# Attention's output projection: fp32r products of high and low parts in place of float32 products

## The chip, the core and the metric

The kernel runs on one core of one Trainium2 chip. The metric is the device time of one execution in microseconds (us).

## What is computed

Two layers, each of an attention-like or expert part and a feed-forward part, over 8 batches of 512 tokens with 256 features. The change lies in the second layer's attention: 16 heads of 64, one key and value head shared by all, a causal mask, and one extra "null" key and value. Cut to what matters:

```
q = (layernorm(x) @ Wq) in 16 heads of 64, scaled;   k, v = layernorm(x) @ Wkv
sim = q k^T + bias (16 x 512 x 512), causal and padding mask, with a null column
out = softmax(sim) v                  # 8 x 512 x 1024
out = out @ Wo                        # Wo: 1024 x 256, the product that is changed
return layernorm(out) * g_out
```

## The kernel before

The kernel has stages one after another, each a block in which five engines run programs of their own and meet at semaphores: the experts and first feed-forward part (to about 437 us of the profile), `setup_attention` (to about 457), `attention_phase` (to about 1300), and the second feed-forward part.

**Attention.** Each batch has 8 pairs of heads (`PAIRS`), each pair 4 steps, one for each block of 128 queries in the order 0, 3, 1, 2 (`ORDER`), so that a step's scores have 128, 512, 256 or 384 columns. In every step and for both heads, TensorE makes scores into `psS` (`scores`, L1187 and L1188); VectorE adds the bias and takes the extreme (`biased_max`, L1038); ScalarE takes exponentials (L900); GpSimd normalises (L844), after VectorE's `totals` have given the pair's reciprocal sums. Six steps later TensorE turns the probabilities with transposes (`turn`, L1199, head 0 first and then head 1), ScalarE copies head 0's result to `keep` (L908) and VectorE head 1's (L1066); the next `turn` of a head waits for that head's copy. Every second step TensorE multiplies the turned probabilities with the values into `psO` (`weighted`, L1210). Eight steps are thus in flight, and each engine's order of work is written out by hand in its `step`.

**The projection.** When a pair's `psO` is full, ScalarE copies it to `o_t`, first thing in the fourth step of the pair after next (`outputs_t`, L918; 128 partitions are two heads of 64, 512 columns are queries). The next overwriting `weighted` waits for this copy (`ot_ready`). TensorE projects it a pair later, in the third and fourth steps, two blocks of queries in each (`project`, L1276), accumulating over the pairs into `psW`. The operands are float32, and each product of 256 columns appears as two instructions in the profile.

**VectorE's fourth step.** Its order is `biased_max` for two heads, `null_shift` (L1046), the copy of `turned_out` (L1066), then parts of layer norms of the next or last batch that are dealt out over steps 0 to 24 of a batch, `keys_lo` (L1094 to L1104) in step 16, and such.

**High and low parts.** Elsewhere float32 operands are already split: ScalarE writes `hi` as fp32r, VectorE the difference as `lo`, and `three_products` (L34 to L36) adds hi·hi, hi·lo and lo·hi.

**Setup.** SP loads the first batch's `x1t` and more. VectorE makes the low parts of Wq and Wkv, the first layer norm, then `null_q` (L729), of which ScalarE makes `null_hi` (L686). TensorE makes the null value's projection from `w.wo` (L745). `w.wo` itself is loaded in the first stage, by `load_projections`. Attention's loop over the batches runs three times over two batches; the first and last batch stand outside it.

**Drain.** After the last pair VectorE makes the FFN weights (`quantise_ffn_weights`, L1423 and on) and then the last layer norm; the stage ends with them.

Of the kernel before, what the change touches and what calls it, by code (L numbers as in the profile page):

```python
# [6 lines left out]
F32R = mybir.dt.float32r  # L7
# [41 lines left out]
def f32(ap):  # L49
    return ap.bitcast(F32)  # L50
# [598 lines left out]
def load_projections(eng, dram, w, sem):  # L649

    eng.dma_start(w.wq_raw[:], dram.wq.rearrange("(c p) n -> p c n", p=P)).then_inc(sem.wq_in, 16)
    eng.dma_start(w.wkv_raw[:], dram.wkv.rearrange("(c p) n -> p c n", p=P)).then_inc(sem.wq_in, 16)
    eng.dma_start(w.wo[:], dram.wo.rearrange("(j p) n -> p j n", p=P)).then_inc(sem.wo_in, 16)
    eng.dma_start(w.null_k[:], dram.cond[0].partition_broadcast(P)).then_inc(sem.att_in, 16)
    for half in range(2):
        eng.dma_start(w.null_v[half * D:(half + 1) * D, :], dram.cond[1].rearrange("(d a) -> d a", a=1)
                      ).then_inc(sem.att_in, 16)
    eng.dma_start(w.null_bias[:], dram.null_bias.rearrange("(h a) -> h a", a=1)).then_inc(sem.att_in, 16)
    eng.dma_start(w.g_in[:], dram.g_in_t).then_inc(sem.att_in, 16)
    eng.dma_start(w.g_out[:], dram.g_out.partition_broadcast(P)).then_inc(sem.att_in, 16)  # L660


def setup_attention(nc, dram, w, ps, sem):

    with ExitStack() as ctx:
# [7 lines left out]
        with nc.Block() as block:  # L673
            @block.sync
            def _(sp):
                sp.dma_start(w.x1t[:], dram.x1[0].rearrange("(t p) n -> p t n", p=P)).then_inc(sem.x1_in, 16)
                sp.dma_start(w.mask[D:D + 1], dram.mask.unsqueeze(0)).then_inc(sem.mask_in, 16)
                load_bias(sp, dram, w, range(EARLY, EARLY + 2), sem)

            @block.scalar  # L680
            def _(act):
                act.wait_ge(sem.wq_in, 32)
                nc.scalar.activation(w.wq_hi[:], wq_raw[:], ACT.Copy).then_inc(sem.wqh_ready, 1)
                nc.scalar.activation(w.wkv_hi[:], wkv_raw[:], ACT.Copy).then_inc(sem.wqh_ready, 1)
                act.wait_ge(sem.null_q_ready, 1)
                nc.scalar.activation(w.null_hi[:], null_q[:].rearrange("p (c h) -> p c h", h=NH), ACT.Copy  # L686
# [25 lines left out]
            def _(dve):  # L712
# [4 lines left out]
                for half in range(2):  # L717
# [8 lines left out]
                layer_norm(nc.vector, w.x1t, w.stat, w.mean_var, w.work, w.seed, range(LN_STAGES)  # L726
                           ).then_inc(sem.ln_ready, 1)
                dve.wait_ge(sem.null_prod, 1)
                nc.vector.tensor_reduce(null_q[:], null_prod[:], X, ALU.add)  # L729
# [20 lines left out]
def attention_phase(nc, dram, w, ps, sem):  # L750
# [14 lines left out]
    with ExitStack() as ctx:  # L765
# [18 lines left out]
        pr = w.turned_p  # L784
        o_t = sb("o_t", [P, 2, S])
        out_raw = sb("out_raw", [P, TT, H])
# [26 lines left out]
        with nc.Block() as block:  # L813
# [80 lines left out]
            def _(act):  # L894
# [19 lines left out]
                def outputs_t(n, pp):  # L914
                    act.wait_ge(sem.pv_done, 2 * n + 2)
                    if not known(n, 2):
                        act.wait_ge(sem.wo_done, 2 * n - 2)
                    nc.scalar.activation(o_t[:, pp], psO[:], ACT.Copy).then_inc(sem.ot_ready, 1)  # L918

# [104 lines left out]
            def _(dve):  # L1024
# [36 lines left out]
                def turned_out(J, j, g):  # L1061
# [4 lines left out]
                    nc.vector.tensor_copy(turned_of(j, 1, 0, n), psT[:, 1, 0:n]).then_inc(sem.pb_ready, 1)  # L1066

                def null_weights_lo(b):
                    dve.wait_ge(sem.null_nh_ready, b + 1)
                    nc.vector.tensor_tensor(null_nt[NULL_ROWS[2]], psB[0:NH], f32(null_nt[0:NH]), ALU.subtract  # L1070
                                            ).then_inc(sem.null_nt_ready, 1)
# [47 lines left out]
                def step(b, i, par, behind, ahead):  # L1119
                    n = PAIRS * b + i // 4  # L1120
                    biased_max(b, i, par)
                    if i % 4 == 3:
                        null_shift(n, i // 4, par)
                    if i % 4 == 0 and (behind or i):
                        totals(n - 1, (i // 4 - 1) % PAIRS, par if i else 1 - par)
# [34 lines left out]
                for i in range(TLAG):  # L1160
                    if i == 0:
                        totals(PAIRS * B - 1, PAIRS - 1, 1)
                    _, J, j = lagged(B, i, TLAG)
                    turned_out(J, j, group(B, i, TLAG))
                    if i == PNT + 1:
                        null_weights_lo(B - 1)
                quantise_ffn_weights(dve, nc, w, sem)
                norm_out(B - 1)
# [4 lines left out]
            def _(pe):  # L1173
# [89 lines left out]
                def project(b, n, p, half):  # L1263
# [8 lines left out]
                    for i in range(2):  # L1272
                        t = 2 * half + i
                        out = psW[:, half, i * H:(i + 1) * H]
                        cols = slice(t * P, (t + 1) * P)
                        last = pe.matmul(out, o_t[:, p % 2, cols], w.wo[:, p], start=(p == 0 and i == 0), stop=False,  # L1276
                                         skip_group_check=True)
                        if p == PAIRS - 1:
# [552 lines left out]
def named_semaphores(new):  # L1831
# [83 lines left out]
    sem.null_d_ready = new("null_d_ready")  # L1915
    sem.null_p_ready = new("null_p_ready")
    sem.ot_ready = new("ot_ready")
    sem.pnt_done = new("pnt_done")
# [45 lines left out]
def build(nc, dram):  # L1964

    with ExitStack() as ctx:
# [23 lines left out]
        with ExitStack() as att:  # L1990
# [9 lines left out]
            w.wkv_raw = att_sb("w_wkv_raw", [P, HC, 2 * D])  # L2000
            w.wo = att_sb("w_wo", [P, PAIRS, H])
            with ExitStack() as moe:
# [21 lines left out]
            w.seed = att_sb("w_seed", [P, TT], I32)  # L2024
            w.bias_b = att_sb("w_bias_b", [P, NH - EARLY, SPAN])
            w.wq_hi = att_sb("w_wq_hi", [P, HC, NH * D], F32R)
            w.wq_lo = att_sb("w_wq_lo", [P, HC, NH * D], F32R)
# [76 lines left out]
```

## Time and profile before

| | |
|---|---|
| median of 3 runs | 1453.21 us (1450.84 to 1454.32) |
| the profiled execution's own time | 1449.1 us |
| its span, first to last instruction | 1447.0 us |
| mean granted TensorE clock | 0.949 of full |
| TensorE, VectorE, ScalarE, GpSimd busy | 87%, 72%, 53%, 38% |
| projection products in float32 | 512 instructions |

The profile is one execution. In its rows PE is TensorE, PEld its weight loads, DVE is VectorE, ACT ScalarE, POOL GpSimd, SP SyncE; a q behind the name is the engine's queue of instructions or DMAs. L12 is line 12 of the kernel. "[0.29 <-DVE keep L1066]" says that the engine was idle for 0.29 us before the instruction, until VectorE's instruction of line 1066 released it; "issue" is idle time for which the profile shows no such release. Times are us from the span's start unless marked ns. In a row of a stretch the busy times stand in the order PE, PEld, DVE, ACT, POOL.

### The profile page before, as it was taken

What the parts mean: (1) busy time and instruction counts of PE and PEld (TensorE: products, weight loads), DVE (VectorE), ACT (ScalarE), POOL (GpSimd) and SP (SyncE); (2) the same over time, 40 slices, a digit from 0 to 9 for tenths busy, and PEclk for the clock granted to TensorE, in tenths of its full rate; (3) what the DMA queues carried; (4) which work ended last, traced back from release to release, by engine and by line L of the source; (5) the groups of instructions that cost most, each with busy time, mean ns of one, the idle gap of its engine ahead of it and who ended that gap; (6) DMA issues with size and microseconds to landing.
All of it is one profiled execution on the core that took longest, in us unless ns stands there. A gap on an engine that the chain in (4) does not pass through costs nothing. (4 is left out here: it accounts for less than half of the span.)

```text
span 1447.0 us, 29659 instructions
## 1 busy us (share of the span) xinstructions
PE 1255.0 (87%) x8705; PEld 998.7 (69%) x8710; DVE 1035.3 (72%) x2788; ACT 763.9 (53%) x1940; POOL 553.6 (38%) x834
## 2 busy tenths in 40 slices
PE   4999989998973699999999999999999999944866
PEld 2777877787861478778777877877787788831223
DVE  5566666656555677887887888878878878763986
ACT  3223223232221466676766767666677677624853
POOL 1333323232322576445344444454454545510014
PEclk9999999999985799999999999999999999976987
DMA  6233212210204400001000010010010000202115
GB/s 231 63 128 103 74 51 80 102 72 15 88 15 135 163 15 2 2 2 31 2 19 16 2 31 2 1 32 2 2 31 2 6 12 1 76 14 64 58 56 176
DMA packets 51039, 71.52 MB, mean 49 GB/s; under 512 B 4497, under 2 KB 43665, under 8 KB 48850
## 3 DMA queue, kind: packets, MB, share of 16 engines
q1 hardware_dynamic: 50338, 69.60, 14.4%
q8 instruction: 69, 1.13, 0.3%
q14 instruction: 72, 0.59, 0.1%
q10 hardware_dynamic: 560, 0.20, 0.1%
HBM read 57.07 MB, written 12.72 MB: 48 GB/s over the span
## 5 line engine op out<-in xcount | busy, mean ns | idle before, releaser
L844 POOL TENSOR_SCALAR scores<-scores,att_rinv 128x128 f32<-128x128 f32 (+3 forms) x512 | 264.2, 532 | 195.9 <-DVE att_rinv L1056 195.9
L900 ACT ACTIVATE scores<-scores,att_top 128x128 f32<-128x128 f32 (+3 forms) x512 | 281.6, 553 | 78.5 <-DVE att_top L1038 78.1
L1038 DVE CUSTOM_DVE_ANT_0 scores<-ps_y,w_bias_b,null_s 128x128 f32<-128x128 f32 x448 | 229.6, 547 | 85.3 <-PE ps_y L1188 78.9
L261 POOL TENSOR_TENSOR act_w<-act_g,wide_w 128x512 f32<-128x512 f32 x64 | 105.6, 1649 | 279.7 <-DVE act_g L379 274.1
L1187 PE MATMUL ps_y<-k_hh,q_hl 128*128 128x256 f32 (+2 forms) x512 | 190.6, 381 | 14.8 <-DVE att_top L1038 7.4
L908 ACT ACTIVATE keep<-ps_up 128x128 f32<-128x128 f32 (+3 forms) x256 | 111.9, 437 | 167.7 <-PE ps_up L1199 163.8
L1199 PE MATMUL ps_up<-ident,scores 128*128 128x128 f32 x1280 | 190.6, 274 | 9.9 <-DVE keep L1066 9.2
L208 ACT ACTIVATE hid_hi<-hid 128x512 fp32r<-128x512 f32 x80 | 50.5, 631 | 241.8 <-DVE hid L397 241.7
L1199 PEld LDWEIGHTS ps_up<-ident,scores 128*128 128x128 f32 x1280 | 150.7, 140 | 31.1 <-issue 13.0
L1210 PE MATMUL ps_a<-keep,w_val 128*64 128x128 f32 x2560 | 171.0, 281 | 0.7 <-DVE keep L1066 0.7
L851 POOL TENSOR_SCALAR w_q_hm<-q_hl 64x512 fp32r<-64x512 f32 x128 | 76.6, 611 | 227.9 <-ACT q_hl L923 227.9
L1188 PE MATMUL ps_y<-w_k_lm,w_q_hm 128*128 128x256 f32 (+2 forms) x512 | 163.3, 327 | 0.0
L1210 PEld LDWEIGHTS ps_a<-keep,w_val 128*64 128x64 f32 x2560 | 139.7, 138 | 21.5 <-issue 18.5
L1276 PE MATMUL ps_gate<-w_wo,o_t 128*128 128x256 f32 x512 | 139.7, 392 | 0.0
L1066 DVE COPY keep<-ps_up 128x128 f32<-128x128 f32 (+3 forms) x256 | 125.3, 489 | 10.1 <-PE ps_up L1199 5.4
L1187 PEld LDWEIGHTS ps_y<-k_hh,q_hl 128*128 128x128 f32 x512 | 97.6, 191 | 47.5 <-issue 22.2
L34 PE MATMUL ps_y<-w_down_hi,hid_hi 128*128 128x256 f32 x320 | 92.7, 290 | 26.2 <-DVE y L360 18.7
L379 DVE TENSOR_TENSOR act_g<-ps_gate,leak 128x512 f32<-128x512 f32 x80 | 55.3, 692 | 80.4 <-ACT leak L202 80.4
L1188 PEld LDWEIGHTS ps_y<-w_k_lm,w_q_hm 128*128 128x128 f32 x512 | 97.9, 191 | 7.8
L1276 PEld LDWEIGHTS ps_gate<-w_wo,o_t 128*128 128x128 f32 x512 | 86.1, 190 | 17.1 <-issue 10.8
L900 ACT ACTIVATION_READ_ACCUMULATOR scores<-scores,att_top 128x1 f32 x512 | 96.9, 189 | 0.0
L1076 DVE TENSOR_TENSOR q_hl<-ps_a,q_hl 64x512 fp32r<-64x512 f32 x128 | 88.2, 689 | 12.0 <-ACT q_hl L923 8.0
(236 smaller groups left out, 2585.0 us busy)
## 6 DMA issues: line engine op xcount, KB each, us to landing
wide_w<-token_w_dram SPq DMA_DIRECT2D x16, 1024.0 KB, 4.6
x_raw<-in_x_t_dram SPq DMA_DIRECT2D x8, 512.0 KB, 3.8
x_nat<-in_x_nat_dram SPq DMA_DIRECT2D x8, 512.0 KB, 4.8
x_dram<-x_nat SPq DMA_DIRECT2D x8, 512.0 KB, 2.9
w_x1t<-x_dram SPq DMA_DIRECT2D x8, 512.0 KB, 4.3
c_dram<-out_raw SPq DMA_DIRECT2D x8, 512.0 KB, 3.2
c2t<-c_dram SPq DMA_DIRECT2D x8, 512.0 KB, 3.7
x_tile<-x_dram SPq DMA_DIRECT2D x8, 512.0 KB, 4.3
```

Of the source, the lines that this page charges most:

```text
L34: pe.matmul(out, w_hi, x_hi, start=start, stop=False, skip_group_check=loose)
L261: nc.gpsimd.tensor_tensor(act_w[:, k % 2], act_g[:, k % 2], wide_w[:, k], ALU.mult).then_inc(sem.act_w_ready, 1)
L844: nc.gpsimd.tensor_scalar(s, s, rinv[:, pp, q, hh:hh + 1], 0.0, ALU.mult, ALU.add).then_inc(sem.p_normed, 1)
L900: nc.scalar.activation(s, s, ACT.Exp, scale=-1.0, bias=top[:, pp, q, hh:hh + 1], accum_out=lsum[:, pp, q, hh:hh + 1]).then_inc(sem.exp_don ...
L908: nc.scalar.activation(turned_of(j, 0, 0, n), psT[:, 0, 0:n], ACT.Copy).then_inc(sem.pa_ready, 1)
L1038: dve.tensor_tensor_reduce(scores_of(pp, hh, q), psS[:, hh, 0:n], bias_of(w, h)[:, CAUSAL[q]:CAUSAL[q] + n], 1.0, null_s[:, par, q, h:h + ...
L1066: nc.vector.tensor_copy(turned_of(j, 1, 0, n), psT[:, 1, 0:n]).then_inc(sem.pb_ready, 1)
L1187: pe.matmul(psS[:, hh, 0:n], q_hl[:, pp, hh, cols], k_hh[:, par, 0:n], start=True, stop=False)
L1188: pe.matmul(psS[:, hh, 0:n], q_hm[:, pp, hh, cols], k_lm[:, par, 0:n], start=False, stop=True).then_inc(sem.qk_done, 1)
L1199: last = pe.transpose(psT[:, hh, k * P:(k + 1) * P], s[:, k * P:(k + 1) * P], w.ident[:])
L1210: last = pe.matmul(psO[hh * D:(hh + 1) * D, cols], val[:, par, k], turned_of(at, hh, k, P), start=(k == 0), stop=(k == q))
L1276: last = pe.matmul(out, o_t[:, p % 2, cols], w.wo[:, p], start=(p == 0 and i == 0), stop=False, skip_group_check=True)
```

## The change

The pair's output is no longer copied as float32. ScalarE writes `o_hi` in fp32r (same place and size as the copy before), and VectorE subtracts it from `psO` into `o_lo`. `ot_ready` now comes from VectorE. `project` calls `three_products` with high and low parts of both operands. The parts of `Wo` are made in the setup. The float32 weights lie in room that the bias of later heads fills afterwards, so they are loaded in the setup rather than in the first stage. A scratch area of the runtime for DMA descriptors is made smaller; the kernel issues no DMA from GpSimd.

```diff
 def load_projections(eng, dram, w, sem):
-    eng.dma_start(w.wo[:], dram.wo.rearrange("(j p) n -> p j n", p=P)).then_inc(sem.wo_in, 16)
 def setup_attention, SP:
                 sp.dma_start(w.x1t[:], dram.x1[0].rearrange("(t p) n -> p t n", p=P)).then_inc(sem.x1_in, 16)
+                sp.dma_start(w.wo, dram.wo.rearrange("(j p) n -> p j n", p=P)).then_inc(sem.wo_in, 16)
                 sp.dma_start(w.mask[D:D + 1], dram.mask.unsqueeze(0)).then_inc(sem.mask_in, 16)
 ScalarE, after wq_hi and wkv_hi:
+                act.wait_ge(sem.wo_in, 16)
+                nc.scalar.activation(w.wo_hi[:], w.wo, ACT.Copy).then_inc(sem.woh_ready, 1)
                 act.wait_ge(sem.null_q_ready, 1)
 VectorE, after the layer norm:
+                dve.wait_ge(sem.woh_ready, 1)
+                nc.vector.tensor_tensor(w.wo_lo[:], w.wo, f32(w.wo_hi[:]), ALU.subtract)
                 dve.wait_ge(sem.null_prod, 1)
 def attention_phase:
-        o_t = sb("o_t", [P, 2, S])
+        o_hi = sb("o_hi", [P, 2, S], F32R)
+        o_lo = sb("o_lo", [P, 2, S], F32R)
 ScalarE, outputs_t:
-                    nc.scalar.activation(o_t[:, pp], psO[:], ACT.Copy).then_inc(sem.ot_ready, 1)
+                    nc.scalar.activation(o_hi[:, pp], psO[:], ACT.Copy).then_inc(sem.oh_ready, 1)
 VectorE:
+                def outputs_lo(n, pp):
+                    dve.wait_ge(sem.oh_ready, n + 1)
+                    nc.vector.tensor_tensor(o_lo[:, pp], psO[:], f32(o_hi[:, pp]), ALU.subtract).then_inc(sem.ot_ready, 1)
 VectorE, step, after biased_max:
                     if i % 4 == 3:
                         null_shift(n, i // 4, par)
+                    if i % 4 == 3 and (behind or i >= 11):
+                        outputs_lo(n - 2, i // 4 % 2)
                     if i % 4 == 0 and (behind or i):
                         totals(n - 1, (i // 4 - 1) % PAIRS, par if i else 1 - par)
 VectorE, drain, after turned_out:
+                    if i % 4 == 3:
+                        outputs_lo(PAIRS * B + i // 4 - 2, i // 4 % 2)
                     if i == PNT + 1:
                         null_weights_lo(B - 1)
+                outputs_lo(PAIRS * B - 1, 1)
                 quantise_ffn_weights(dve, nc, w, sem)
 TensorE, project:
-                        last = pe.matmul(out, o_t[:, p % 2, cols], w.wo[:, p], start=(p == 0 and i == 0), stop=False,
-                                         skip_group_check=True)
+                        last = three_products(pe, out, o_hi[:, p % 2, cols], o_lo[:, p % 2, cols], w.wo_hi[:, p],
+                                              w.wo_lo[:, p], p == 0 and i == 0, False, loose=True)
 build:
-            w.wo = att_sb("w_wo", [P, PAIRS, H])
+            w.wo = w.bias_b[:, 8:10].rearrange("p h n -> p (h n)")[:, 0:PAIRS * H].rearrange("p (j n) -> p j n", j=PAIRS)
+            w.wo_hi = att_sb("w_wo_hi", [P, PAIRS, H], F32R)
+            w.wo_lo = att_sb("w_wo_lo", [P, PAIRS, H], F32R)
```

## Rows read from the trace of the kernel before

**Rows 1.** The page's first part: span, busy time and share of each engine, instructions.
```profile
span 1447.0 us, 29659 instructions
...
PE 1255.0 (87%) x8705; PEld 998.7 (69%) x8710; DVE 1035.3 (72%) x2788; ACT 763.9 (53%) x1940; POOL 553.6 (38%) x834
```
**Rows 2.** Busy time by stretch (stretch, length, busy us and instructions, clock, DMA), mid-attention.
```profile
800.00:900.00 100.00, 96.67 (x767) 80.19 (x766) 81.16 (x264) 69.87 (x207) 46.43 (x86) 1.00 0.04 12
```
**Rows 3.** Timeline, TensorE (start, us, line, tiles, count): projection, next; scores, next.
```profile
801.74 1.03 PE L1276 MATMUL ps_gate<-w_wo,o_t 128*128 128x256 f32 x4
802.60 0.60 PE L1224 MATMUL ps_a<-ident,w_x1t 128*128 128x128 f32 x4
...
808.99 0.28 PE L1187 MATMUL ps_y<-k_hh,q_hl 128*128 128x256 f32 x1
...
809.46 0.38 PE L1199 MATMUL ps_up<-ident,scores 128*128 128x128 f32 x2
```
**Rows 4.** Groups of VectorE's instructions in the first stage (busy us, mean ns | idle before).
```profile
L379 DVE TENSOR_TENSOR act_g<-ps_gate,leak 128x512 f32<-128x512 f32 x80 | 55.3, 692 | 80.4 <-ACT leak L202 80.4
...
L302 DVE TENSOR_TENSOR x_lo<-x_raw,x_hi 128x1024 fp32r<-128x1024 f32 x8 | 16.4, 2047 | 9.1 <-ACT x_hi L178 9.1
```
**Rows 5.** Waits from 750 to 1150 us: us in total, times, longest.
```profile
DVE scores L1038 <- PE ps_y L1188: 36.6, 60, 0.9
...
PE ps_up L1199 <- DVE keep L1066: 3.9, 14, 0.3
```
**Rows 6.** The tile `o_t` (ns min/median/max, first and last start): ScalarE's copies.
```profile
L918 ACT ACTIVATE o_t<-ps_a x64: 573/582/597, 512.9 to 1276.5; 128x512 f32<-128x512 f32 x64
```
**Rows 7.** Timeline, a hinge at which TensorE waits (one of three in a batch).
```profile
842.10 0.69 DVE L1066 COPY keep<-ps_up 128x512 f32<-128x512 f32 x1
...
842.94 0.41 PE L1199 MATMUL ps_up<-ident,scores 128*128 128x128 f32 x2 [0.29 <-DVE keep L1066]
```
**Rows 8.** Timeline, the hinge with little slack (one in a batch).
```profile
876.15 0.69 DVE L1066 COPY keep<-ps_up 128x512 f32<-128x512 f32 x1
...
876.97 0.60 PE L1199 MATMUL ps_up<-ident,scores 128*128 128x128 f32 x4
...
877.16 0.35 DVE L1038 CUSTOM_DVE_ANT_0 scores<-ps_y,bias_a,null_s 128x128 f32<-128x128 f32 x1 [0.32 <-PE ps_y L1188]
```
**Rows 9.** Timeline, the pair with the next batch's keys and values (one in a batch).
```profile
925.42 0.69 DVE L1066 COPY keep<-ps_up 128x512 f32<-128x512 f32 x1
...
927.38 0.35 DVE L1038 CUSTOM_DVE_ANT_0 scores<-ps_y,w_bias_b,null_s 128x128 f32<-128x128 f32 x1 [0.30 <-PE ps_y L1188]
...
932.11 0.50 PE L34 MATMUL ps_a<-xn_hi,w_wq_hi 128*128 128x512 f32 x1 [1.21 <-DVEq L1104]
```
**Rows 10.** Timeline, a hinge with slack (one of three in a batch).
```profile
864.84 0.69 DVE L1066 COPY keep<-ps_up 128x512 f32<-128x512 f32 x1
...
866.21 0.60 PE L1199 MATMUL ps_up<-ident,scores 128*128 128x128 f32 x4
866.31 0.35 DVE L1038 CUSTOM_DVE_ANT_0 scores<-ps_y,w_bias_b,null_s 128x128 f32<-128x128 f32 x1 [0.78 <-PE ps_y L1188]
```
**Rows 11.** Timeline, TensorE at the jump of the attention loop.
```profile
977.07 0.38 PE L1187 MATMUL ps_y<-k_hh,q_hl 128*128 128x256 f32 x1 [2.02 <-issue]
```
**Rows 12.** Timeline, the setup stage of attention.
```profile
437.83 0.38 SPq L676 DMA_DIRECT2D w_x1t<-x_dram  x1
...
444.47 2.29 DVE L723 TENSOR_TENSOR w_wq_lo<-keep,w_wq_hi 128x2048 fp32r<-128x2048 f32 x1
...
453.05 2.28 DVE L729 TENSOR_REDUCE null_q<-null_prod 128x32 f32<-128x2048 f32 x1
```
**Rows 13.** Timeline, the drain after the last pair.
```profile
1274.95 0.07 DVE L1423 MEMSET most<- 128x14 f32 x1
...
1276.50 0.60 ACT L918 ACTIVATE o_t<-ps_a 128x512 f32<-128x512 f32 x1 [1.89 <-PE ps_a L1210]
```
**Rows 14.** Busy time by stretch, the loop's jump; the granted clock stands after ACT and POOL.
```profile
975.00:980.00 5.00, 2.98 (x27) 2.77 (x28) 1.94 (x10) 1.84 (x8) 0.72 (x3) 0.84 0.03 10
```

More of the change, by code:

```diff
@@ L1916, in named_semaphores @@
     sem.null_p_ready = new("null_p_ready")
+    sem.oh_ready = new("oh_ready")
+    sem.woh_ready = new("woh_ready")
     sem.ot_ready = new("ot_ready")
@@ L2056 @@
     from concourse.bass_utils import run_bass_kernel_spmd
-    nc = bacc.Bacc("TRN2", target_bir_lowering=False, num_devices=1)
+    nc = bacc.Bacc("TRN2", target_bir_lowering=False, num_devices=1, dynamic_dma_scratch_size=2048)
     a = {n: np.asarray(v) for n, v in inputs.items()}
```

## The prediction

> **What bounds the kernel now.** I read the page's shares first [rows 1], then the busy times of a middle stretch of attention [rows 2]. Over the span TensorE is busy 87% and VectorE 72%. In the attention stretch TensorE is busy 96.7 of 100 us at a granted clock of 1.00 and VectorE 81.2. So TensorE sets the pace there, but a share is a mean, and the reader should look for the places where it is not so. The list of waits for 400 us of attention (about 32 head pairs) has them [rows 5]: TensorE waits 14 times for VectorE's copy of turned probabilities into `keep`, and VectorE waits 60 times, 36.6 us in all, for scores. The two engines take turns; each is the late one in parts of a batch. 64 head pairs go by, some 12.1 us each (63 intervals from 512.9 to 1276.5) [rows 6].
>
> The place that matters is the fourth step of every pair and the first of the next. I call it the hinge: TensorE makes scores, VectorE takes two biased maxima, then `null_shift`, then the `keep` copy; the second half of TensorE's next `turn` waits for that copy. The change puts its new VectorE instruction between `null_shift` and the copy.
>
> **TensorE's part.** One call of `project` now runs two float32 products of 256 columns, each as two instructions: four instructions took 802.60 − 801.74 = 0.86 us [rows 3]. The new call runs six fp32r products of 256 columns with weights of 128x128. The nearest rows are the scores, of the same form with new weights each time: four took 809.46 − 808.99 = 0.47 us, 0.117 each [rows 3]. Six cost 0.70. Gain 0.16 a call, 0.31 a pair, 64 x 0.31 = 20 us at most. The upper bound on the gain is zero cost of switching types; the rows show none. The lower bound is no gain, if the two more weight loads don't hide; the scores load weights for each product at this same pace, so I take 0.31.
>
> A page rule would make this a little better. The Trainium skill ("TensorE: Matmul & The Clock Gate", Back-to-back issue gap) puts back-to-back products at N/2.4 + 2.5 ns, 109 ns for 256 columns. The rows show 117. By the page a call would gain 0.20 and the whole 64 pairs 26 us; the sum goes by the row.
>
> **VectorE's part.** `outputs_lo` is a subtraction of 128x512 from PSUM and SBUF, 62 times on the path and twice in the drain. The same form took 692 ns as `act_g` [rows 4]; I take 0.70. ScalarE's `o_hi` has the size of the old `o_t` copy, 0.58 [rows 6], and moves nowhere.
>
> **What 0.70 does at the hinge.** I went through one batch (836 to 940) pair by pair. The copy's end plus 0.15 is the earliest start of the second half of `turn`; that half starts 0.22 after the first. When TensorE is already waiting, nothing absorbs the new instruction.
>
> - Three pairs of eight wait already. At [rows 7] the copy ends at 842.79, `turn` resumes at 842.94 after 0.29 idle. Each pays 0.70. In two of them the 0.16 gained before the scores comes off, since VectorE waits for scores later in the pair; in the third it doesn't. 0.54 + 0.54 + 0.70 = +1.78.
> - One pair has 0.2 of slack: copy end 876.84, `turn` 876.97, so its second half at 877.19. VectorE waits only 0.32 for its next scores [rows 8] and then runs without a wait through the layer-norm pieces. It pays 0.70 − 0.32 = +0.38.
> - One pair has keys and values in it. `turn` has slack, but VectorE waits 0.30 at 927.38, is then busy until `keys_lo`, and TensorE stands 1.21 for that [rows 9]. 0.70 − 0.30, and 0.05 because it starts after the layer-norm pieces with a drain: +0.45.
> - Three pairs have 0.75 to 1.35 of slack. At [rows 10] the copy ends at 865.53, `turn` starts at 866.21 and VectorE waits 0.78 for scores. These keep the gain: −0.21, −0.16 (the rest of it is lost, as VectorE is late in the following stretch) and −0.32.
>
> Sum: 1.78 + 0.38 + 0.45 − 0.69 = +1.92 a batch, six middle batches +11.5. Twice the second kind of pair falls on the loop's jump, where TensorE stands 2.02 us for nothing the profile shows [rows 11] and 0.70 is covered: −0.16 in place of +0.38, together −1.1. The first batch, by the same reading with six new instructions, gives +1.1; the last, with no keys to prepare and slacks of 0 to 0.7, +2.3. Attention: +13.8.
>
> What is late next: `totals`, hence GpSimd's normalising, moves with VectorE. It has well over 0.7 before `turn` needs its data, so I cost it at nothing; without that cover it would be the same 0.70, at the same place, not twice. `weighted` now waits for VectorE rather than ScalarE before it overwrites PSUM. In VectorE's order `outputs_lo` is ahead of the copy that `turn` waits for, and `turn` is ahead of `weighted`, so this wait always ends first.
>
> **Setup.** `wo_lo` is 128x2048, two SBUF operands, as large as `w_wq_lo`: 2.29 us [rows 12]. It goes in between the layer norm and `null_q`, on VectorE's chain that ends the stage (L729 starts at 453.05 right after the norm). +2.3. GpSimd is idle then; beside its work `x_lo`, half as large, took 2.05 [rows 4], by which it would be 4.1. The load of `w.wo` is moved to SP's queue, behind `x1t` (437.83) and ahead of mask and bias [rows 12]; ScalarE's `wo_hi` comes behind it, and VectorE waits for that. What then queues behind ScalarE's wait is `null_hi`, which needs VectorE's `null_q` from after 455 anyway. Load and copy have 15 us from 437.83 to 453.05, so nothing. Behind them in SP's queue the bias of heads 2 and 3 comes later; they are wanted after the first pair's steps, so nothing again. Bounds: nothing if all hides, 6 us if load and copy ended 4 us late. Its removal from the first stage (one issue) I cost at nothing; it hid behind TensorE work there.
>
> **Drain.** After the last pair VectorE starts to quantise the FFN weights at 1274.95, before ScalarE's last `o_t` (1276.50 to 1277.10) [rows 13]. This chain runs on VectorE to the end of the stage. Now it must first wait for `o_hi` and subtract: 1277.10 + 0.70 + 0.1 = 1277.9. +2.9, between nothing and 3.0.
>
> **Sum.** 13.8 + 2.3 + 2.9 = +19.0. The profiled execution took 1449.1 with a span of 1447.0; that gives 1468.1. It lies 4.1 below the median of 1453.2, by which it would be 1472.2. I take 1471.
>
> **The rivals.**
>
> *VectorE hides it: faster.* VectorE waited 36.6 us in the 400 us, and 32 new instructions take only 22 [rows 5]. If these waits absorbed all, TensorE's 19.8 would stand against setup and drain of 5.2: −14.6, 1439 us. It decides where slack at the hinge reaches 0.70 in all pairs. Three pairs with none speak against it. 0.08. A half-way case, more slack than I read, comes out within 0.2%: 0.06.
>
> *Nothing is absorbed.* If the later placing makes VectorE the bound in all 62 pairs: 62 x 0.54 = 33.5, plus 5.2: 1492; without any of TensorE's gain, 62 x 0.70 + 5.2 = 48.6: 1502. VectorE would be at (81.2 + 5.6) of 100, which speaks against a full bound. 0.10.
>
> *TensorE's clock falls.* Its stalls at the hinge grow from 0.29 to about 1.0, and for `keys_lo` from 1.21 to 1.7. In the 5 us with the stall of 2.02 the granted clock was 0.84, between the levels of 1.2 and 2.4 GHz, so 5 x 0.16 = 0.8 us were lost [rows 11, 14]. If each of the three waiting pairs of a batch brings such a dip, that is 24 x 0.8 = 19: 1490. The Trainium skill ("TensorE: Matmul & The Clock Gate", HAM oscillation) warns of just this after waits; after the stall of 1.21 the first product took 0.50 [rows 9], and a stretch with several shorter stalls has a clock of 1.00 [rows 2]. 0.14.
>
> **How the numbers follow.** A measurement of this kernel can tell about 0.2%, 3 us. Main case 0.62, and the rivals as above: faster 0.08, same 0.06, slower 0.86. The main case's own range is 1462 to 1480 (half or one and a half of the hinge's 13.8, and setup and drain at their bounds). The range for 8 in 10 is 1455 to 1492: it leaves out the faster case, the same case and the far part of the second.
>
> **What would show it.** Right: `project` calls at 0.70, about 0.7 us `o_lo` instructions ahead of the 128x512 copies, TensorE waiting for `keep` in more pairs and about 1.0 us at a time, a batch some 1.9 us longer, TensorE busy less than 95% of attention and VectorE about 86%, and the FFN quantising 2.9 later against the last `weighted`. Wrong: a hinge with no longer waits (then faster), products slower than 0.117 each, a clock below 1.00 in the middle of attention, or a setup stage longer by more than 3 us.

## The result, and the profile after

Measured: **1470.1 us** (median of 4 runs, 1468.8 to 1471.2) against 1453.0 for the kernel before beside it (1450.8 to 1454.3). The ratio is 1.0116, with a 95% interval of 1.0102 to 1.0130. The change makes the kernel slower by about 17 us. The forecast was 1471. The profiled execution took 1469.8, with a span of 1467.7, 20.7 longer than [rows 1].

The page's first part, and two stretches of 100 us of attention (columns as in [rows 2]):

```profile
span 1467.7 us, 30237 instructions
...
PE 1249.8 (85%) x8961; PEld 1004.5 (68%) x8966; DVE 1072.7 (73%) x2853; ACT 767.1 (52%) x1941; POOL 553.6 (38%) x834
```
```profile
800.00:900.00 100.00, 94.01 (x798) 78.99 (x800) 84.39 (x271) 69.21 (x204) 45.10 (x82) 1.00 0.04 12
1000.00:1100.00 100.00, 94.30 (x786) 79.36 (x785) 83.34 (x267) 68.71 (x204) 45.15 (x82) 0.98 0.04 12
```

TensorE has less to do (1249.8 us against 1255.0) although it runs 256 instructions more, and it is busy 94.0 of 100 us where it was 96.7. VectorE has 37 us more. A kernel that hands work from the busier engine to the less busy one got slower, so the shares alone don't say which way the time goes; what each piece of work costs at its place is taken apart below.

Timeline of TensorE at one call of `project`, then of the hinge behind it (start, us, line, tiles):

```profile
846.33 0.39 PE L34 MATMUL ps_gate<-w_wo_hi,o_hi 128*128 128x256 f32 x1
846.55 0.28 PE L35 MATMUL ps_gate<-w_wo_lo,o_hi 128*128 128x256 f32 x1
846.67 0.28 PE L36 MATMUL ps_gate<-w_wo_hi,o_lo 128*128 128x256 f32 x1
...
847.14 0.34 PE L1201 MATMUL ps_y<-k_hh,q_hl 128*128 128x384 f32 x1
```
```profile
850.81 0.17 DVE L1051 TENSOR_TENSOR null_d<-att_top,null_s 128x8 f32<-128x8 f32 x1
850.89 0.69 DVE L1075 TENSOR_TENSOR o_lo<-ps_a,o_hi 128x512 fp32r<-128x512 f32 x1
...
851.50 0.68 DVE L1071 COPY keep<-ps_up 128x512 f32<-128x512 f32 x1
...
852.33 0.41 PE L1213 MATMUL ps_up<-ident,scores 128*128 128x128 f32 x2 [0.83 <-DVE keep L1071]
```

This is the hinge of [rows 7]. TensorE stood 0.29 us there and stands 0.83 now. The copy starts 0.61 after `o_lo`, as VectorE's neighbours overlap a little.

Waits from 750 to 1150 us, as in [rows 5]:

```profile
DVE scores L1043 <- PE ps_y L1202: 24.5, 45, 2.5
...
PE ps_up L1213 <- DVE keep L1071: 9.3, 13, 0.8
```

VectorE's waits for scores shrank by 12 us, and TensorE's for `keep` grew by 5.4 with nearly the same count. The tiles (ns min/median/max, first and last start) answer to [rows 6]; the work is as large as it was taken to be:

```profile
L923 ACT ACTIVATE o_hi<-ps_a x64: 578/583/601, 517.6 to 1292.6; 128x512 fp32r<-128x512 f32 x64
L1075 DVE TENSOR_TENSOR o_lo<-ps_a,o_hi x64: 678/684/693, 521.0 to 1293.2; 128x512 fp32r<-128x512 f32 x64
```

Setup and drain, which answer to [rows 12] and [rows 13]:

```profile
453.48 2.28 DVE L731 TENSOR_TENSOR w_wo_lo<-w_bias_b,w_wo_hi 128x2048 fp32r<-128x2048 f32 x1
455.68 2.28 DVE L733 TENSOR_REDUCE null_q<-null_prod 128x32 f32<-128x2048 f32 x1
...
1292.62 0.60 ACT L923 ACTIVATE o_hi<-ps_a 128x512 fp32r<-128x512 f32 x1 [1.89 <-PE ps_a L1224]
...
1293.24 0.69 DVE L1075 TENSOR_TENSOR o_lo<-ps_a,o_hi 128x512 fp32r<-128x512 f32 x1 [2.12 <-ACT o_hi L923]
...
1293.89 0.07 DVE L1437 MEMSET most<- 128x14 f32 x1
```

By stage, the span's 20.7 are: first stage 0.4, setup 2.2, the first steps of attention up to 504 us 2.1, attention 11.6, drain 2.3, FFN 2.1. The first stage and the FFN have the same work in both kernels but for the load of `Wo`, so I take their 2.5 for run to run; by the medians the two kernels differ by 17.1 and not by 20.7.

### The profile page after: what moved, and what is told of

It is laid out like the page before. It is cut to its first block and busy times, and to the rows that moved or that the text cites. A ratio compares the mean times of both kernels' runs of the same rounds, so it can differ in the third digit from the quotient of the medians.

```text
span 1467.7 us, 30237 instructions
## 1 busy us (share of the span) xinstructions
PE 1249.8 (85%) x8961; PEld 1004.5 (68%) x8966; DVE 1072.7 (73%) x2853; ACT 767.1 (52%) x1941; POOL 553.6 (38%) x834
## 5 line engine op out<-in xcount | busy, mean ns | idle before, releaser
L1201 PE MATMUL ps_y<-k_hh,q_hl 128*128 128x256 f32 (+2 forms) x512 | 180.4, 361 | 17.8 <-DVE att_top L1043 9.8
L1224 PE MATMUL ps_a<-keep,w_val 128*64 128x128 f32 x2560 | 174.6, 285 | 0.7 <-DVE keep L1071 0.7
L1224 PEld LDWEIGHTS ps_a<-keep,w_val 128*64 128x64 f32 x2560 | 142.9, 141 | 22.6 <-issue 19.9
L36 PE MATMUL ps_y<-w_down_hi,hid_lo 128*128 128x256 f32 x320 | 91.0, 284 | 0.0
L35 PE MATMUL ps_y<-w_down_lo,hid_hi 128*128 128x256 f32 x320 | 90.9, 284 | 0.0
```

The lines of the kernel that those rows point to most:

```text
L36: return pe.matmul(out, w_lo, x_hi, start=False, stop=stop, skip_group_check=loose)
L1201: pe.matmul(psS[:, hh, 0:n], q_hl[:, pp, hh, cols], k_hh[:, par, 0:n], start=True, stop=False)
L1224: last = pe.matmul(psO[hh * D:(hh + 1) * D, cols], val[:, par, k], turned_of(at, hh, k, P), start=(k == 0), stop=(k == q))
```

## The experiments

Each was timed beside the kernel before. "Attention" below is the time from the start of the first pair's 384-column maxima on VectorE to that of the last pair's, in the profiled execution: 773.6 in the kernel before, 784.7 in the changed one. It leaves out the setup and the drain, but not the first batch, in which TensorE's granted clock rises at other times in other executions: that batch alone lies up to 4.4 below the kernel before (with setup and drain hidden) and up to 2.0 above. So the last column has the six middle batches alone, the sum of their differences from the kernel before. Attention starts at 488.2 us in the kernel before, and in the others, with the run's first stage, setup and clock, between 488 and 495.

| kernel | us (runs) | ratio, 95% | attention | six middle batches |
|---|---|---|---|---|
| changed kernel | 1470.1 (4) | 1.0102 to 1.0130 | 784.7 | +7.9 |
| products alone | 1444.0 (5) | 0.9933 to 0.9962 | 762.4 | −7.4 |
| subtraction alone | 1471.5 (4) | 1.0114 to 1.0149 | 788.6 | +10.9 |
| behind the copy | 1461.3 (5) | 1.0050 to 1.0080 | 776.7 | +3.2 |
| subtraction twice | 1501.4 (5) | 1.0326 to 1.0362 | 811.0 | +29.3 |
| setup and drain hidden | 1455.8 (11) | 1.0013 to 1.0035 | 773.1 | +3.5 |
| split on GpSimd | 1458.4 (7) | 1.0024 to 1.0052 | 779.3 | +7.8 |
| ahead of the maxima | 1457.7 (6) | 1.0025 to 1.0049 | 779.3 | +7.2 |
| GpSimd after null_d | 1460.8 (6) | 1.0050 to 1.0075 | 781.4 | +9.0 |
| products, setup hidden | 1440.4 (6) | 0.9911 to 0.9935 | 764.0 | −7.6 |
| GpSimd after normalising | 1460.7 (5) | 1.0035 to 1.0062 | 779.1 | +5.5 |
| three places mended | 1464.0 (5) | 1.0070 to 1.0097 | 782.0 | +7.2 |
| GpSimd, place by pair | 1446.6 (12) | 0.9942 to 0.9975 | 768.3 | −3.7 |

### Which part costs: products, subtraction, its place

```diff
 products alone: no outputs_lo; ot_ready comes from ScalarE
-   three_products(pe, out, o_hi, o_lo, w.wo_hi, w.wo_lo, ...)
+   three_products(pe, out, o_hi, o_hi, w.wo_hi, w.wo_lo, ...)
```


> The changed kernel without VectorE's subtraction: the third product takes o_hi again in place of o_lo (so the low part of the output is left out of the computation and the high one counted twice), and ot_ready comes from ScalarE as before. TensorE has the same six products a call. Theory A (the subtraction at the hinge is the loss): TensorE's 0.31 us a pair is kept only where TensorE sets the pace; by my tally of the before trace -1.4 us a batch, -12 in attention, +2.2 setup, 0 in the drain: about 1443. Rival B (the products themselves, their weight loads or TensorE's clock are the loss): no faster than 1453, near 1465.


```diff
 subtraction alone: the kernel before, and at the hinge and in the drain
+   nc.vector.tensor_tensor(o_lo[:, pp], psO[:], o_t[:, pp], ALU.subtract).then_inc(sem.ot_ready, 1)
```


> The kernel before, float32 products of o_t and all, with VectorE's subtraction psO - o_t put at the same place of its fourth step and into the drain; its result is not used, and ot_ready comes from VectorE. Setup as before. Theory A: each hinge at which TensorE already waits pays 0.55 us, hinges with slack over 0.6 nothing: about +2.1 a batch, +17 in attention, +2.3 in the drain: about 1472. Rival B: VectorE's waits hide it; 1453 to 1457.


```diff
 behind the copy: VectorE's step, fourth of a pair
-   outputs_lo(...)
    turned_out(J, j, ...)
+   outputs_lo(...)
```


> The changed kernel with the subtraction moved behind the copy to keep in VectorE's fourth step; nothing else. Theory A (the order at the hinge matters): turn no longer waits for it, weighted waits about 0.2 us for it instead; stretches in which VectorE never waits still pay. +0.3 us a batch in place of +1.1, and some 3 us less in the last batch: about 1462. Rival C (only VectorE's total work matters): as the changed kernel, 1470.


```diff
 subtraction twice: in outputs_lo, into a tile that nothing reads
+   nc.vector.tensor_tensor(o_more[:], psO[:], f32(o_hi[:, pp]), ALU.subtract)
```


> The changed kernel with a second, equal subtraction just before the first, into a tile that nothing reads. Theory A: most slack at the hinges is used up, so it costs 0.6 us in six pairs of eight: +3.9 a batch, about 1500. Rival B: VectorE is hidden in most pairs and the loss is elsewhere: under 1480.

All four came within 1.5 us of the first theory. The kernel before took 1451.7 beside them, so the products alone are worth 7.7 us with their setup, and 11.2 in attention. The subtraction alone costs 15.0 in attention. The two don't simply add up: 15.0 less 11.2 would be 3.8, and the changed kernel has 11.1. Where TensorE waits for VectorE, faster products gain less or nothing, so with the subtraction in place they bring only 3.9 (788.6 − 784.7). Moved by one instruction, behind the copy, the subtraction costs 8.0 less in attention, 4.7 of it in the middle batches: TensorE gets the copy on time, and the work falls in part on VectorE's waits for scores. The first subtraction costs 784.7 − 762.4 = 22.3, and the second 811.0 − 784.7 = 26.3; three of its pairs, in which TensorE's granted clock falls, grew by 1.3 to 1.6 more than their like in other batches, and one grew by 1.6 less, as the changed kernel has a dip there and this one has not. About 3 of the 26.3 are thus dips. The trace of the subtraction alone shows the price by itself; the line in the second fence is the start of `null_d` at [rows 7] in the kernel before:

```profile
853.32 0.17 DVE L1047 TENSOR_TENSOR null_d<-att_top,null_s 128x8 f32<-128x8 f32 x1
853.41 0.68 DVE L1071 TENSOR_TENSOR o_lo<-ps_a,o_t 128x512 fp32r<-128x512 f32 x1
...
854.01 0.68 DVE L1067 COPY keep<-ps_up 128x512 f32<-128x512 f32 x1
...
854.83 0.41 PE L1209 MATMUL ps_up<-ident,scores 128*128 128x128 f32 x2 [0.83 <-DVE keep L1067]
```
```profile
841.97 0.17 DVE L1046 TENSOR_TENSOR null_d<-att_top,null_s 128x8 f32<-128x8 f32 x1
```

From `null_d`'s start to the copy's end it is 1.37 us; in the kernel before it was 0.82 (841.97 to 842.79). An instruction of 0.69 lengthens the chain by 0.55, and that is what the waiting pairs of this kernel paid. Read side by side with the kernel before over four middle batches, ten of their twelve grew by 0.51 to 0.56, two by 0.35 to 0.39, and the slack ones by at most 0.01. This kernel also answers the rival with TensorE's clock. After 530 us its granted clock falls once, behind a jump of the loop (0.82 from 785 to 790), and behind none of its 19 stalls of 0.81 to 0.83 for `keep`; it loses 10.9 in the middle batches all the same.

### Can it be hidden on VectorE?

```diff
 setup and drain hidden: behind the copy, and
+   normed_lo(0, 0, 1)
+   nc.vector.tensor_tensor(w.wo_lo[:], w.wo, f32(w.wo_hi[:]), ALU.subtract)   # no more in the setup
    keys_lo(0, 0)
 quantise_ffn_weights: the last outputs_lo behind its first two reductions
```


> The kernel with the subtraction behind the copy (e3_behind_copy, 1461.3), and besides: wo_lo is made in attention's first VectorE wait (4.9 us long at keys_lo of batch 0), with SP holding back the bias of the heads that use the same room; and the last outputs_lo stands behind the first two reductions of the FFN weights. Theory A (setup pays wo_lo's 2.2 us and the drain 2.3 us in full, because both stand in a chain of VectorE alone): 4 us less, about 1457. Rival (these stages are covered elsewhere): 1461.


```diff
 ahead of the maxima: setup and drain as above, VectorE's step, fourth of a pair
+   outputs_lo(...)
    biased_max(b, i, par)
```


> Subtraction ahead of biased_max in the fourth step, where VectorE often waits 0.3 to 0.7 us for scores; setup and drain as in e5. Theory A: pairs in which VectorE never waits pay the same as in the changed kernel, those with the wait pay less: 2 us less in attention and 4 in setup and drain, about 1464. If the wait absorbed all of it, as e5 or better, 1457.

In both, TensorE waits for `wo_lo` before the first batch, and SP holds back the bias of the heads that use the room of `Wo` until it is made. Hiding setup and drain brought 5.5 us (1461.3 to 1455.8), a little more than the 4.3 expected. The middle batches stayed as they were (+3.5 for +3.2). The profiled execution, the fastest of eleven, has a first batch 4.0 shorter than behind the copy, with a higher granted clock from 480 to 490 us; its attention of 773.1 is therefore no sign that the subtraction costs nothing.

The place ahead of the maxima missed the expectation on the good side, 1457.7 for 1464. The place is hardly the reason: its middle batches are 7.2 longer than in the kernel before, for 7.9 in the changed one, as some pairs gained by VectorE's waits for scores and others lost. Of the 12.8 by which its profiled span is shorter than the changed kernel's, 4.0 lie ahead of attention, 3.4 in the first batch, 0.7 in the middle ones, 1.2 in the last and 3.5 behind. How much of this is the hidden setup and how much the earlier rise of TensorE's clock isn't separated. Neither place is free, and on VectorE the change only comes to within 0.1 to 0.4% of the kernel before, behind the copy.

### The subtraction given to GpSimd

```diff
 split on GpSimd: ScalarE copies psO into o_t (float32) as before; GpSimd, behind its fourth normalising
+   nc.gpsimd.tensor_scalar(o_hi[:, pp], o_t[:], 1.0, 0.0, ALU.mult, ALU.add)
+   nc.gpsimd.tensor_tensor(o_lo[:, pp], o_t[:], f32(o_hi[:, pp]), ALU.subtract)
 wo_lo as in the last two
```


> VectorE makes nothing for the projection: ScalarE copies psO to a float32 tile as before the change (ot_ready), and GpSimd makes o_hi and o_lo from it after its fourth normalising, some 1.9 us a pair of an engine that is busy 45%. wo_lo as in e5. Theory A (only VectorE's place at the hinge costs): as the products alone (1444) less the setup's 2.2, plus 0 to 3 for GpSimd: 1442 to 1446, faster than before. Rival D (GpSimd's two SBUF reads hold up VectorE's short operations, or its later normalising holds up turn): 1450 or more.

A miss, on the side of rival D: 1458.4. GpSimd had the time (it is busy 60 of 100 us with the split). Its two operations take 0.61 and 1.28 us. The timeline of one pair shows the dearest case:

```profile
904.17 0.61 POOL L865 TENSOR_SCALAR o_hi<-o_t 128x512 fp32r<-128x512 f32 x1
904.87 1.28 POOL L868 TENSOR_TENSOR o_lo<-o_t,o_hi 128x512 fp32r<-128x512 f32 x1
904.91 1.25 DVE L1069 TENSOR_TENSOR null_d<-att_top,null_s 128x8 f32<-128x8 f32 x1
```

`null_d` is 128x8 and takes 0.17 us alone. It begins 0.04 after `o_lo` and ends 0.01 after it. It stands ahead of the copy that TensorE waits for. Added over the run, the 64 of `null_d` are 36.4 us here and 17.5 in the products alone. The Trainium skill ("SBUF — State Buffer", Who interferes with whom) says that a VectorE instruction with two SBUF inputs shares a port pair with a GpSimd instruction that reads SBUF, and that the later one is held until the other ends. By that rule `null_d` ends with `o_lo`, and the trace agrees, 906.16 and 906.15.

```diff
 after null_d: GpSimd, ahead of the split; the last pair's parts by ScalarE and VectorE
+   pool.wait_ge(sem.null_d_ready, n + 3)
```


> The split on GpSimd again, with one edge added: GpSimd begins it only once VectorE has written null_d of the hinge at hand; and the last pair's parts are made as in the run with setup and drain hidden (ScalarE's o_hi, VectorE's subtraction inside the quantising of the FFN weights). Theory A: the first split on GpSimd (1458.43) lost its gain because null_d, an operation of 0.17 us that stands on the path of every hinge, ran beside GpSimd's two operations: in its trace the 64 null_d are 36.4 us in all, against 17.5 with the products alone, and those of the third pair of a batch are 1.25 each. That is 19 us, of which some 12 on the path. With null_d out of the way, and 2 off for the drain, 1444 to 1449 (1446), with 60 of the 64 null_d at 0.17 to 0.2. Rival B: the cost moves to the operations that come next beside GpSimd, att_sum and the reciprocal, whose result GpSimd and the transposes wait for: no better than 1453. Rival C: GpSimd's pair of operations, begun up to a microsecond later and 1.97 long, is late for the output projection: TensorE waits for o_lo at most hinges and the time is 1455 or more.

A miss in time, and rival B: 1460.8. `null_d` fell to 19.2 us as forecast, and the batch's third pair, 0.8 to 0.9 longer than in the kernel before with the last place, is now 0.14 shorter. TensorE has no wait of 0.6 us or more for `o_lo`, so it is not rival C. The cost went to the next short operation:

```profile
857.82 1.27 POOL L869 TENSOR_TENSOR o_lo<-o_t,o_hi 128x512 fp32r<-128x512 f32 x1
858.25 0.87 DVE L1083 TENSOR_TENSOR att_sum<-att_sum,null_p 128x8 f32<-128x8 f32 x1
```

`att_sum` alone takes 0.16. The 64 are 30.7 us here, 16.4 in the split before and 10.2 in the products alone.

```diff
 after normalising: GpSimd's step i % 4 == 2
+   outputs_hi_lo(...)
    query_copy(...)
```


> The same split on GpSimd, moved once more: behind the two normalisings that follow att_rinv and ahead of the query copies, where GpSimd stands idle for 2.6 to 4.3 us in every pair waiting for q_hl, and where VectorE works on long operations (maxima and copies of PSUM, 0.5 to 0.75 each) and not on null_d or att_sum. The last run moved the cost from null_d (36.4 us in all, then 19.2) to att_sum (16.4, then 30.7), and the batch's third pair fell from +0.9 to -0.14 while the first, second and sixth rose. Theory A, the price of GpSimd's work is paid only by VectorE's shortest operations beside it and by nothing else: null_d and att_sum both fall back to the 17 to 19 and 10 us of the products alone, and the time is that of the products alone with the setup hidden (1440.35), plus the drain: 1443 (1441 to 1446), faster than the kernel before. Rival B: GpSimd's reads slow VectorE's long operations too or the split makes the query copies late (idle before them is 2.6 us at the least, the pair takes 1.97): 1450 or more. Rival C: o_lo is late for the output projection: it would show as TensorE waiting for o_lo, 1450 or more.

> The six products alone (the third product takes o_hi again, so the low part of the outputs is left out of the result; 1444.0) with the low part of the weights made in VectorE's first wait of attention instead of in the setup. It is what the three products would give with the outputs' low part for nothing. Theory A: the setup's 2.3 us come off whole, since VectorE waits at that place, and TensorE's clock rises as early as in the kernel before, which is another 0 to 2: 1441 (1439 to 1442.5). Rival: the subtraction of 2.3 to 3 us delays the first batch's keys by as much as it saved: 1444.

The floor, the products alone with the setup hidden, which leaves the outputs' low part out of the result, came as expected: 1440.4. The moved split missed again, 1460.7, though both short operations were back (20.2 and 10.4 us). Set side by side with the floor, pair by pair, three pairs of a middle batch pay: one 1.2 us in every batch, one 1.1 in every second batch, and one 0.3 to 0.4, which I have not explained. The two dear ones:

```profile
840.90 1.26 POOL L868 TENSOR_TENSOR o_lo<-o_t,o_hi 128x512 fp32r<-128x512 f32 x1
840.92 1.53 DVE L1135 TENSOR_SCALAR w_k_lm<-w_mask 1x512 fp32r x1
...
855.46 1.30 POOL L874 TENSOR_TENSOR out_raw<-out_raw,w_g_out 128x512 f32<-128x512 f32 x1 [0.76 <-DVE out_raw L644]
...
860.19 0.36 PE L34 MATMUL ps_gate<-w_wo_hi,o_hi 128*128 128x256 f32 x1 [1.20 <-POOL o_lo L868]
```

The mask's row, 1x512, takes 0.42 alone. In the other pair GpSimd had the scaling of `out_raw` in front of the split, and TensorE stood 1.20 for `o_lo`. That is rival C, in this one pair. In the six middle batches the three make 12.7 of the 13.1 above the floor. Another 5.6 of the profiled span lie ahead of attention, where TensorE's clock rose late (0.50 from 480 to 485 us, 0.66 in the floor).

```diff
 three places mended
-   SCALE_OUT, LARGEST = (21, 22), (23, 24)
+   SCALE_OUT, LARGEST = (24, 24), (27, 28)
+   if i == KV + 3 and ahead: pool.wait_ge(sem.kl_ready, b + 2)   # ahead of the split
 drain: the third last pair is split two steps earlier
```


> The last kernel with three places mended that its trace showed. There null_d and att_sum did fall back (20.2 and 10.4 us in all, as forecast), but in every batch of the loop two pairs of heads paid: one 1.1 us, where the row of the mask (L1135, from mask to k_lm, 1x512, 0.42 us alone) ran beside o_lo and took 1.53 on the way to the next batch's scores; and one 1.2 us, where GpSimd had the scaling of out_raw (1.3 us, twice) ahead of the split and TensorE waited for o_lo. Here GpSimd waits for the keys' low part in that one pair, the scaling of out_raw and its maxima stand three steps later in the batch, and in the drain the third last pair is split as early as it can be. Theory A, that GpSimd's split costs only what stands beside it on VectorE's shortest operations or queues behind it: 2.3 us less in each of seven batches and 1 in the drain, 1443.5 (1441 to 1447), faster than the kernel before by 0.4 to 0.8%. Rival B: the moved scaling now stands beside null_d and att_sum, or its maxima at a hinge, and takes back 1 to 2 us a batch: 1451 to 1457. Rival C: the 1.1 and 1.2 us come back as another wait: no better than 1458.

1464.0, worse than every case in the expectation. It is rival B's mechanism at a larger price. The wait for the keys took back all of its 1.1 us and the late `o_lo` 0.5 of 1.2, but the scaling in its new place held `null_d` for 3 us once a batch:

```profile
857.46 2.06 POOL L850 TENSOR_SCALAR scores<-scores,att_rinv 128x256 f32<-128x256 f32 x4
858.99 3.04 DVE L1075 TENSOR_TENSOR null_d<-att_top,null_s 128x8 f32<-128x8 f32 x1
859.49 2.52 POOL L874 TENSOR_TENSOR out_raw<-out_raw,w_g_out 128x512 f32<-128x512 f32 x2
```

`null_d` starts beside the end of a normalising (857.46 + 2.06 = 859.52); the two scalings follow back to back, and `null_d` ends with the second (862.03 and 862.01). It did not get through between them.

```diff
 place by pair: SCALE_OUT and LARGEST as at first
+   if i in (4, 20, 24): outputs_hi_lo(...)          # behind the fourth normalising
+   if i in (2, 10, 14, 18, 30): outputs_hi_lo(...)  # ahead of query_copy; at 18 with the wait
```


> The split on GpSimd with its place chosen pair by pair from the traces of the four kernels before. What each pair of heads of a middle batch took, beyond the products alone with the setup hidden: directly behind the fourth normalising 0.3, -0.1, 1.0, 0.1, 0.4, 0, 0, 0 us; ahead of the query copies 0, 0.3, 0, 0.1, 1.1, 1.2, 0, 0; there with the wait for the mask's row and with the scaling of out_raw moved 0, 0.3, 0, 0.1, 0, 0.7, 1.4, 0. So: pairs 1, 5 and 6 behind the fourth normalising, the others ahead of the query copies, pair 4 with the wait for the keys' low part, the scaling of out_raw back in its old place. Theory A, that the price is only what stands beside GpSimd on VectorE's short operations or queues behind it, makes the middle batches as short as with the products alone (sum +0.1 a batch), so 1440.35 and 1.7 for the drain: 1442.5 (1440 to 1446), faster than the kernel before by 0.4 to 0.8%. Rival B, that the costs move once more when the places are mixed, since each place was measured with its neighbours otherwise: 1449 to 1458. Rival C, a cost of GpSimd's work that shows in no pair but in the setup or the drain: the pairs are as forecast and the time is still over 1449.

**1446.6** (1442.3 to 1451.7, 12 runs), ratio 0.9959: faster than the kernel before and 23.5 us faster than the changed one, 4 above the value expected and 0.6 above its range. Most pairs of the middle batches are within 0.25 us of the floor; one pair pays 0.5 to 0.6 in every second batch (TensorE stands 0.86 there for `keep`), and two pairs at the loop's second jump 0.4 each. Its attention is 4.2 longer than the floor's (768.3 to 764.0) and what follows it 2.3, which with the floor's 1440.4 makes 1446.9. The profiled execution is the slowest of the twelve: its attention also starts 5.1 later than the floor's, which this sum leaves out and the median doesn't show. Its busy times:

```profile
800.00:900.00 100.00, 95.53 (x813) 80.17 (x812) 83.13 (x270) 71.53 (x211) 60.43 (x98) 1.00 0.04 12
```

VectorE is busy 83.1, about as in the floor's trace, where the same stretch has 82.9; TensorE is at 95.5 and in the changed kernel at 94.0.

## Why the prediction was right, and where its terms were off

The mechanism was right: the loss comes from VectorE's new instruction ahead of the copy, in the pairs in which TensorE has no slack. Several terms were off, and part of the total's closeness is luck.

- **TensorE, 0.31 a pair: held.** From the start of `weighted` to the second product behind one call it was 2.39 us before (848.39 to 850.78) and is 2.24 in the products alone (847.18 to 849.42), 0.15 a call. Once started, the products follow each other in 0.117 to 0.12. The formula of the Trainium skill ("TensorE: Matmul & The Clock Gate", Back-to-back issue gap), 0.109, stands there for a product by itself; the stream measured more, as the row had it. In the pairs that are bound by TensorE the products alone gained 0.29 to 0.31. The switch of types was put at nothing and isn't: a call takes 0.81 (846.33 to 847.14) and not 0.70, as its first product, behind a float32 instruction, takes 0.1 longer. The scores behind the old float32 call paid for their switch too (0.37 from 850.41 to 850.78, where it is 0.19 now), so the gain stayed.
- **The hinge, 0.70 a waiting pair: mis-sized, it is 0.55.** I took the instruction's duration. VectorE's neighbours overlap by 0.08, and `null_d` had a gap behind it that `o_lo` fills. Without the pair with the dip below, and from start to start of `null_d`, two of the three waiting pairs paid 0.35 to 0.41 for the 0.54 forecast, and the third 0.54 to 0.57 for 0.70. That the products' 0.16 comes off in two of them and not in the third was right.
- **The pair with slack 0.2, +0.38: too much.** 0.20 to 0.25 in four middle batches. At the two jumps of the loop, forecast −0.16 each, it was +1.0 and 0.0: the granted clock falls behind the first of these stalls and not behind the second, and in the kernel before it is the other way round.
- **The keys' pair, +0.45: it differed by batch.** 0.1 in three batches and 0.3 to 0.6 in the other three. In the first three the kernel before had lost 0.14 more in a short layer-norm operation of VectorE (0.65 from its start to `keys_lo`, 831.41 to 832.06, for 0.51 in the others and in the changed kernel), so the slack in front of `keys_lo` was not constant; why is not shown, nor the rest of the difference. The clock falls in the second three, but behind the copy the same pairs grew by 0.4, and by 0.2 in the first three, without a dip.
- **The slack pairs, −0.21, −0.16, −0.32, together −0.69:** −0.16, −0.31, −0.29, together −0.76. Held.
- **A batch, +1.92:** the six middle ones measured 0.8, 1.1, 1.4, 1.5, 2.2 and 1.0, together 7.9 against 10.4 forecast. With 0.55 for 0.70 the same tally gives about 1.2 a batch. First and last batch: 1.2 and 2.5, forecast 1.1 and 2.3.
- **The clock: partly the rival's way.** "A clock below 1.00 in the middle of attention" was named as a sign of being wrong, and it is there. Before, the granted clock falls once after 530 us, at a jump of the loop. In the changed kernel it falls six times for some 3 us each, between the levels of 1.2 and 2.4 GHz in a stretch of 5 us: behind two of the 16 stalls of 0.82 or 0.83 for `keep` (597.5 and 1054.6), behind all three stalls of 1.8 for the keys (740.0, 942.1, 1145.9) and at one jump (784.7). The rival had a dip at each of 24 waiting pairs, so it was wrong in the count. Most dips cost little. The dear one is in the fifth middle batch: its pair grew by 1.95 where the like ones grew by 0.4, so it cost 1.6, twice the 0.8 that I read off the loop's jump, and it is in the 2.2 above. The pair with the dip behind 597.5 grew no more than its like. The case that the Trainium skill describes ("TensorE: Matmul & The Clock Gate", HAM oscillation) has waits for DMA longer than any of these, so it is not quite this one. The stall of the dear one, and the 5 us behind it; then a stall for the keys with its stretch:

```profile
1054.58 0.41 PE L1213 MATMUL ps_up<-ident,scores 128*128 128x128 f32 x2 [0.82 <-DVE keep L1071]
```
```profile
1055.00:1060.00 5.00, 5.00 (x33) 4.26 (x34) 3.78 (x16) 1.85 (x7) 2.90 (x5) 0.67 0.00 0
```
```profile
942.05 0.61 PE L34 MATMUL ps_a<-xn_hi,w_wq_hi 128*128 128x512 f32 x1 [1.79 <-DVEq L1113]
```
```profile
940.00:945.00 5.00, 3.21 (x11) 2.40 (x10) 4.22 (x12) 2.77 (x8) 0.88 (x2) 0.73 0.01 2
```

- **Setup, +2.3:** 2.2, held; the load of `Wo` landed in time.
- **The first steps, not forecast: +2.1.** TensorE's granted clock rose some microseconds later than before, seen from 475 to 480 us, first before, then after:

```profile
475.00:480.00 5.00, 1.89 (x9) 1.18 (x9) 2.06 (x7) 1.47 (x3) 2.53 (x4) 1.00 1.06 357
```
```profile
475.00:480.00 5.00, 3.81 (x11) 2.32 (x10) 0.00 (x0) 0.90 (x2) 0.00 (x0) 0.50 1.05 358
```

  With the setup hidden some kernels won this back and some did not, so whether it belongs to the change or to the run stays open.
- **Drain, +2.9:** 2.8 where the quantising starts (1293.89 − 1292.62 against 1274.95 − 1276.50, from the last copy of `psO`), and 2.3 by the end of the stage. Held.
- **The sum:** 19.0 forecast, 17.1 by the medians and 20.7 by the two profiled spans. Attention without the dear dip is 10.0 where I had 13.8. Against these 3.8 too many stand the dip's 1.6 and the late rise of 2.1, which the sum lacked. So errors cancelled, and the total is better than its terms by luck. The main case's own range was loosely added too: with every term at its bound it would be about 1459 to 1482 and not 1462 to 1480.
- **The other signs:** TensorE did not wait for `keep` in more pairs (13 times for 14 in the 400 us), and for 0.83 rather than 1.0. VectorE is at 84.4 and 83.3 rather than 86. TensorE is under 95, as forecast.
- **"VectorE hides it"** was wrong for the place chosen and went part of the way for another. The waits were there: behind the copy 8.0 of attention's microseconds are gone, though not all of them.

## What to carry to other kernels

An instruction's price is set by what waits behind it at that place: one step later in the queue, the same subtraction cost 8 us less. On a chain of VectorE, take the step from start to start out of a trace rather than the duration. Work that goes to GpSimd is not free for VectorE: give it a place where VectorE runs long operations on PSUM, look at each of VectorE's smallest SBUF operations after the move, and compare pair by pair with a floor kernel, since one place for all pairs cost 12 to 14 us more than a place chosen by pair. A sum of two changes needs a run of each alone: the products' 11.2 us shrank to 3.9 once VectorE was the late one. And where a stage starts at a low clock, compare its later, repeating part: runs of the kernel before, beside the last experiment, lie between 1447.4 and 1457.4.

## What the runs showed of the hardware

- A VectorE operation of 128x8 on SBUF, 0.17 us alone, took 1.25 beside one GpSimd operation of 1.28, and 3.04 beside the end of one and two more in a row; a row of 1x512 went from 0.42 to 1.53. Operations that read PSUM and SBUF did not stretch: with the split on GpSimd and without it, the 128x512 maxima took 748 ns and `q_hl`'s subtraction 689 (means of 54 to 64 over 400 us).
- In the changed kernel the first fp32r product of a call of `project`, behind a float32 transpose or product, starts its successor after 0.20 to 0.23 us (from 700 to 1200 us, all 80 of them), the following ones after 0.12.
- The granted clock fell after some stalls and not after others as long. For `keep`, of 16 stalls of 0.82 or 0.83 in the changed kernel two had a dip behind them, and of 19 as long with the subtraction alone none. For the keys, three stalls of 1.8 in the changed kernel had one each, and three of 1.85 to 1.88 behind the copy none.
